# Two feed-forward stages: turned logits, a quiet GpSimd during routing, and early steps kept in SBUF

## Chip, cores and metric

One Trainium2 chip, 8 cores, the same program on each. A core handles one half of the tokens of one batch entry (4 entries of 1,024 tokens); in the first stage it computes all 1,024 tokens of its entry, from the attention on its own 512. The metric is the time of the slowest core in microseconds, the median of three runs. Engines: TensorE (PE), VectorE (DVE), ScalarE (ACT), GpSimd (POOL) and SyncE (SP), whose queue issues all transfers.

## The reference

```python
def ffn(x):                                  # x: tokens x 128
    scores = sigmoid(x @ gate_w.T)           # 64 experts
    sc = scores + gate_bias
    # 8 groups of 8 experts: sum of the two best of each, the best 4 groups stay
    # of what stays, the 8 best experts; weights = scores / their sum * 2.5
    y = 0
    for e in range(64):
        y += cw[:, e:e+1] * ((silu(x @ wg[e]) * (x @ wu[e])) @ wd[e])
    return y + (silu(x @ Ws_gate) * (x @ Ws_up)) @ Ws_down
x = x + 0.5 * ffn(layernorm(x))
x = x + attention(layernorm(x))              # 16 heads of 64, rotary positions
x = x + 0.5 * ffn(layernorm(x))
```

All of it is float32. The kernel computes every expert for every token and multiplies by the dense weights cw, which are zero for experts not chosen.

## The kernel before, in words

Three stages follow each other: feed-forward ("first stage", tiles = 8, two blocks of 512 tokens, subs = 2), attention, feed-forward ("second stage", tiles = 4, one block, subs = 1). The change touches the two feed-forward stages only, that is `ffn_stage`.

**Layout.** The hidden tiles are transposed: the hidden units of two experts (a pair) on the 128 partitions, 512 tokens along the free axis. A step k is one pair on one block; pair -1 is the shared expert. There are 66 steps in the first stage and 33 in the second. Each float32 product is made of three float32r matmuls (`split_product`, L478 to L480): high x high, low x high, high x low. A step is gate (3 matmuls), up (3), and down (3) into a PSUM bank that sums over all pairs. For that, the raw weights of a pair are split: ACT rounds to w_hi (L289), POOL subtracts to w_lo (L246; only in the first stage, the second finds w_lo in SBUF). The hidden tile h is split in the same way: ACT makes h_hi (L316), and POOL h_lo (L252); in the first stage DVE does every third one (L463).

**A normal step.** ACT: silu (L326). DVE: silu x routing weight (L391), then x up (L394). Then h_hi, h_lo, and three steps later (LAG) the down matmuls. The routing weight of a pair, spread over 64 partitions for each expert, comes from a matmul with a selector (`route`, L507) for the first pairs (ROUTED, a tuple indexed by subs - 1: 4 pairs in the first stage, 6 in the second); for the others SP loads it from a copy in DRAM, broadcast to partitions (cw_wide, four slots, L209).

**Head of a stage.** Layernorm on DVE; PE turns the normalized tiles; ACT and DVE make x_hi and x_lo; PE computes the logits with experts on partitions (L478 to L480 with gw_hi and gw_lo), ACT the sigmoid (L303), PE turns the scores back to tokens on partitions (`turn_scores`, L524), ACT copies them (L307). Ahead of x_hi, ACT waits for the constant twice and expands it into the selector (L295). POOL splits the gate weights once they have landed (L235, L237).

**Routing chain.** DVE then runs some thirty small dependent instructions, L398 (bias) to L437 (scale), each waiting for the one before: pairwise maxima and minima for the two best of a group (L402 to L410), the best groups (L414 to L423), masking (L426), the eight best experts (L428, L431), weights and sum (L433 to L437). L443 doubles the result, PE turns it (L474), ACT and DVE split it into cw (L336, L448) and ACT copies it for DRAM (L338). The first routing matmul needs all that.

**Early steps.** In the meantime PE runs gate and up of the first `early` steps (8 and 7). Of these the first `loose` steps (6 and 5: subs + 4) are taken out of PSUM: ACT stores silu and a copy of up in two-slot buffers, and POOL multiplies them (L261) into h (shared expert) or into no_weight, during DVE's chain. After the routing, `hidden` for them is one multiplication (L387), and DVE makes their low halves (L458).

**Queues.** Each engine runs in the order written. SP issues weights (load_pair, ring of 8 slots, L200) some pairs ahead; at n == lead it waits for cw to be stored in DRAM (L218), issues the first eight cw_wide loads (L209), and only then goes on with weights.

## Time and profile before

| what | us |
|---|---|
| median of three runs | 536.66 (535.05 to 536.99) |
| the profiled execution, whole | 535.09 |
| its span on the slowest core | 533.3 |
| span of the eight cores | 527.2 to 533.3 |
| PE busy in the span | 462.8 (87%) |
| DVE busy | 373.4 (70%) |
| ACT busy | 282.7 (53%) |
| POOL busy | 262.9 (49%) |
| mean granted PE clock on the slowest core | 0.933 of full |

The first stage takes about the first 177 us of the span, attention runs until 430, and the second stage fills the rest. A busy PE is one that has matmuls in its array; at half the granted clock it is busy as well, and a matmul takes nearly twice as long. Shares over the whole span mix stages with different limits, so the rows below are taken from the stretches around the change.

### The profile page before, as it was taken

What the parts mean: (1) busy time and instruction counts of PE and PEld (TensorE: products, weight loads), DVE (VectorE), ACT (ScalarE), POOL (GpSimd) and SP (SyncE); (2) the same over time, 40 slices, a digit from 0 to 9 for tenths busy, and PEclk for the clock granted to TensorE, in tenths of its full rate; (3) what the DMA queues carried; (4) which work ended last, traced back from release to release, by engine and by line L of the source; (5) the groups of instructions that cost most, each with busy time, mean ns of one, the idle gap of its engine ahead of it and who ended that gap; (6) DMA issues with size and microseconds to landing.
All of it is one profiled execution on the core that took longest, in us unless ns stands there. A gap on an engine that the chain in (4) does not pass through costs nothing. (4 is left out here: it accounts for less than half of the span.)

```text
span 533.3 us, 7020 instructions; the slowest of 8 cores (527.2 to 533.3 us)
## 1 busy us (share of the span) xinstructions
PE 462.8 (87%) x2166; PEld 293.2 (55%) x2166; DVE 373.4 (70%) x615; ACT 282.7 (53%) x462; POOL 262.9 (49%) x194
## 2 busy tenths in 40 slices
PE   0858999999999288699999999999999918789995
PEld 0535888888887165344444444444355415467884
DVE  4697777777777648978688878787741446856663
ACT  2745665666655434255555655555442237457772
POOL 1391666666654411338475656647462014146663
PEclk9996999999999669589999999999999958799998
DMA  6113966575440531210221212111010023299980
GB/s 178 36 44 89 235 169 179 166 179 139 135 119 1 140 94 31 58 46 24 51 45 47 57 38 56 40 46 36 22 21 0 21 78 107 52 237 198 196 152 22
DMA packets 32246, 47.80 MB, mean 90 GB/s; under 512 B 9488, under 2 KB 20752, under 8 KB 32080
## 3 DMA queue, kind: packets, MB, share of 16 engines
q1 hardware_dynamic: 32208, 47.34, 36.6%
q8 instruction: 18, 0.29, 0.2%
q14 instruction: 20, 0.16, 0.2%
HBM read 40.32 MB, written 0.68 MB: 77 GB/s over the span
## 5 line engine op out<-in xcount | busy, mean ns | idle before, releaser
L252 POOL TENSOR_TENSOR ffn_h_lo<-ffn_h,ffn_h_hi 128x512 fp32r<-128x512 f32 x71 | 91.7, 1292 | 83.4 <-ACT ffn_h_hi L316 83.4
L989 DVE TENSOR_REDUCE attn_mx<-attn_max 128x2 f32<-128x1024 f32 x60 | 73.1, 1218 | 32.0 <-PE attn_max L1131 31.9
L889 ACT ACTIVATE attn_p<-attn_st 128x1024 f32<-128x1024 f32 x64 | 65.5, 1024 | 55.7 <-PE attn_st L1163 55.3
L391 DVE TENSOR_TENSOR ffn_sgc<-ffn_bank,ffn_cw_wide 128x512 f32<-128x512 f32 x82 | 56.7, 692 | 46.6 <-ACT ffn_bank L326 42.5
L478 PE MATMUL ffn_bank<-ffn_x_hi,ffn_w_hi 128*128 128x512 f32 x192 | 76.8, 400 | 6.8 <-ACT ffn_up_sb L329 3.2
L326 ACT ACTIVATE ffn_bank<-ffn_bank 128x512 f32<-128x512 f32 x82 | 47.7, 582 | 57.8 <-PE ffn_bank L480 57.7
L479 PE MATMUL ffn_bank<-ffn_x_hi,w_lo 128*128 128x512 f32 x192 | 75.9, 395 | 0.0
L480 PE MATMUL ffn_bank<-ffn_x_lo,ffn_w_hi 128*128 128x512 f32 x192 | 75.3, 392 | 0.0
L1173 PE MATMUL attn_o_ps<-attn_p,attn_vp 128*64 128x512 f32 x256 | 69.0, 618 | 0.1
L316 ACT ACTIVATE ffn_h_hi<-ffn_h 128x512 fp32r<-128x512 f32 x99 | 61.9, 626 | 11.4 <-DVE ffn_h L387 6.1
L811 POOL TENSOR_TENSOR attn_acc_p<-attn_acc_p,attn_p 128x1024 f32<-128x1024 f32 x22 | 58.9, 2675 | 10.2 <-ACT attn_p L889 9.7
L394 DVE TENSOR_TENSOR ffn_h<-ffn_sgc,ffn_bank 128x512 f32<-128x512 f32 x88 | 60.4, 687 | 3.0
L800 POOL TENSOR_TENSOR attn_t<-attn_t,attn_rope 128x512 f32<-128x512 f32 x24 | 34.5, 1438 | 41.9 <-DMA attn_t<-attn_t 41.9
L478 PEld LDWEIGHTS ffn_bank<-ffn_x_hi,ffn_w_hi 128*128 128x128 f32 x192 | 36.0, 188 | 18.9 <-ACT ffn_w_hi L289 4.5
L478 PE MATMUL ffn_bank<-ffn_h_hi,ffn_w_hi 128*128 128x512 f32 x96 | 39.6, 412 | 2.4 <-POOL ffn_h_lo L252 2.4
L480 PEld LDWEIGHTS ffn_bank<-ffn_x_lo,ffn_w_hi 128*128 128x128 f32 x192 | 36.5, 190 | 8.6
L246 POOL TENSOR_TENSOR w_lo<-ffn_raw,ffn_w_hi 128x384 fp32r<-128x384 f32 x32 | 32.9, 1031 | 16.2 <-DVE ffn_h_lo L458 11.8
L479 PEld LDWEIGHTS ffn_bank<-ffn_x_hi,w_lo 128*128 128x128 f32 x192 | 36.1, 188 | 7.5
L479 PE MATMUL ffn_bank<-ffn_h_hi,w_lo 128*128 128x512 f32 x96 | 38.6, 402 | 0.0
L480 PE MATMUL ffn_bank<-ffn_h_lo,ffn_w_hi 128*128 128x512 f32 x96 | 38.1, 397 | 0.0
L808 POOL TENSOR_TENSOR attn_acc_p<-attn_p 128x1024 f32<-128x1024 f32 x8 | 19.0, 2380 | 38.0 <-PE attn_misc L1185 36.2
L1155 PEld LDWEIGHTS attn_st<-attn_q_hi,attn_k_hi 64*128 64x128 f32 x128 | 12.0, 184 | 43.8 <-issue 22.5
(195 smaller groups left out, 805.4 us busy)
## 6 DMA issues: line engine op xcount, KB each, us to landing
ffn_cw_wide<-routing SPq DMA_DIRECT2D x82, 256.0 KB, 4.4
ffn_raw<-in_w_pairs SPq DMA_DIRECT2D x64, 192.0 KB, 6.7
attn_t<-attn_t SPq DMA_DIRECT2D x96, 64.0 KB, 2.0
attn_rden<-softmax_sums SPq DMA_DIRECT2D x14, 128.0 KB, 3.2
attn_w_raw<-in_w_kq SPq DMA_DIRECT2D x8, 128.0 KB, 2.7
attn_rope<-in_rope SPq DMA_DIRECT2D x1, 1024.0 KB, 7.6
x_sb<-in_x SPq DMA_DIRECT2D x1, 512.0 KB, 5.3
attn_p<-in_w_v SPq DMA_DIRECT2D x1, 512.0 KB, 4.1
```

The costliest lines, as they stand in the source:

```text
L252: nc.gpsimd.tensor_tensor(h_lo[:, k % H_RING, :], h[:, k % H_RING, :], h_hi[:, k % H_RING, :].bitcast(F32), ALU.subtract).then_inc(lo_done, 1)
L316: nc.scalar.activation(h_hi[:, k % H_RING, :], h[:, k % H_RING, :], ACT.Copy).then_inc(hi_done, 1)
L326: nc.scalar.activation(dst, gate_ps[k % 2][:], ACT.Silu).then_inc(silu_done, 1)
L391: nc.vector.tensor_tensor(sgc[:, b, :], silu, factor, ALU.mult).then_inc(t_done, 1)
L394: nc.vector.tensor_tensor(h[:, k % H_RING, :], sgc[:, b, :], up_ps[b][:], ALU.mult).then_inc(h_done, 1)
L478: nc.tensor.matmul(out, hi, mov_hi, start=first, stop=False, **kw)
L479: nc.tensor.matmul(out, lo, mov_hi, start=False, stop=False, **kw)
L480: return nc.tensor.matmul(out, hi, mov_lo, start=False, stop=last, **kw)
L811: nc.gpsimd.tensor_tensor(acc_p[:], acc_p[:], slot(U, kb), ALU.add).then_inc(sum_pool, 1)
L889: nc.scalar.activation(p[:, g % RING, :, :], st[:], ACT.Exp, scale=HD ** -0.5).then_inc(exp_done, 1)
L989: nc.vector.tensor_reduce(mx[:, qt, :, kh], max_out(U, n)[:], AX.X, ALU.max).then_inc(max_read, 1)
L1173: last = nc.tensor.matmul(o_ps[i * HD:(i + 1) * HD, :], vp[:, kb, at:at + HD], p[:, g % RING, i, :], start=(kb == 0), stop=(kb == KB - 1))
```

## The change

The first entry of each tuple below is for the second stage (subs = 1), the second entry for the first stage.

- **Logits with tokens on partitions.** For each tile of 128 tokens, x_hi and x_lo are the stationary operand, and the gate weights move: three matmuls of 64 columns a tile, 12 per block of 512. The sigmoid of ACT then writes scores with tokens on partitions. `turn_scores` and the copy are gone.
- **Constants.** The load of twice comes after two weight blocks; its expansion into the selector is done by ACT after the early steps, ahead of cw. POOL's first wait takes in the shared weights (const_in 48). The input of the first stage comes in two transfers.
- **Early steps kept.** `loose` is 9 in the second stage and 10 in the first, and all early steps are loose: ACT writes silu and up to kept_sg and kept_up, one slot for each step. POOL waits until DVE has ended L437 (`picked`) and only then makes their products, in place.
- **Order.** After the routing, the steps come in the new `order`: the shared ones and two kept ones, and then new and kept ones in turn (10, 4, 11, 5, ... in the first stage; 9, 3, 10, 4, ... in the second). Rings and waits count by place in that order. Low halves of kept steps are DVE's; all new ones of the second stage stay with POOL.
- **Sizes.** Routed pairs: 12 in the second stage (before 6), 6 in the first (before 4). Weight slots: 12 in the second, 8 in the first. Weights are split 2 pairs ahead (AHEAD), before 2 x subs.

```diff
-SLOTS = 8
+SLOTS = (12, 8)
+AHEAD = 2
-LOOSE = (4, 4)
+LOOSE = (9, 10)
+LOOSE_FIRST = 2
-ROUTED = (6, 4)
+ROUTED = (12, 6)
...
-        loose = subs + waiting
-        early = loose + 2
-        ahead = 2 * subs
-        on_dve = lambda k: split and k >= loose and k % LOW_SHARE == 0
+        order = list(range(subs + LOOSE_FIRST))
+        waiting = list(range(subs + LOOSE_FIRST, loose))
+        for k in range(loose, steps):
+            order += [k] + waiting[:1]
+            waiting = waiting[1:]
+        place = {k: i for i, k in enumerate(order)}
+        on_dve = lambda k: k < loose or (split and k % LOW_SHARE == 0)
+        weighted = lambda k: place[k] + 1 - subs
+        choices = [k for k in order if 0 <= pair_of(k) < routed]
+        split_before = max(AHEAD, pair_of(loose - 1) + 1) if split else AHEAD
+        def splits_at(k):
+            if block_of(k):
+                return []
+            n = pair_of(k) + 1 + AHEAD
+            return [n] if split_before <= n < PAIRS else []
```

On SP:

```diff
-            sp.dma_start(sh_raw[:], dram["w_shared"]).then_inc(shared_in, 16)
-            sp.dma_start(twice[:], dram["twice"]).then_inc(twice_in, 16)
+            sp.dma_start(sh_raw[:], dram["w_shared"]).then_inc(const_in, 16)
-            lead = SLOTS + ahead
+            lead = slots + AHEAD
             for n in range(PAIRS + lead):
+                if n == 1:
+                    sp.dma_start(twice[:], dram["twice"]).then_inc(twice_in, 16)
```

On POOL:

```diff
+            def product(k):
+                pool.wait_ge(silu_done, k + 1)
+                pool.wait_ge(up_copied, k + 1)
+                nc.gpsimd.tensor_tensor(kept_sg[:, k, :], kept_sg[:, k, :], kept_up[:, k, :], ALU.mult).then_inc(loose_done, 1)
+            for n in range(split_before):
+                split_low(n)
+            pool.wait_ge(picked, 1)
+            for k in range(subs):
+                product(k)
+            for k in range(loose):
+                for n in splits_at(k):
+                    split_low(n)
+            for k in range(subs, subs + LOOSE_FIRST + 1):
+                product(k)
+            for k in range(loose, steps):
+                for n in splits_at(k):
+                    split_low(n)
+                if not on_dve(k):
+                    low_half(k)
+                after = subs + LOOSE_FIRST + 1 + k - loose
+                if after < loose:
+                    product(after)
```

On ACT:

```diff
+            for k in range(loose):
                 act.wait_ge(gate_done, k + 1)
+                nc.scalar.activation(kept_sg[:, k, :], gate_ps[k % 2][:], ACT.Silu).then_inc(silu_done, 1)
+                act.wait_ge(up_done, k + 1)
+                nc.scalar.activation(kept_up[:, k, :], up_ps[k % 2][:], ACT.Copy).then_inc(up_copied, 1)
...
+            act.wait_ge(twice_in, 16)
+            nc.scalar.activation(select[:], twice[:, 0:2 * routed].unsqueeze(2).broadcast_to([P, 2 * routed, F]),
+                                 ACT.Copy).then_inc(selected, 1)
```

On DVE:

```diff
+            def low_half(i):
+                k = order[i]
+                src = kept_sg[:, k, :] if k < subs else h[:, i % H_RING, :]
+                dve.wait_ge(hi_done, i + 1)
+                nc.vector.tensor_tensor(h_lo[:, i % H_RING, :], src, h_hi[:, i % H_RING, :].bitcast(F32), ALU.subtract).then_inc(lo_dve, 1)
...
+            for i in range(subs):
+                low_half(i)
+            for i in range(subs, steps):
+                hidden(i)
+                if i > subs and on_dve(order[i - 1]):
+                    low_half(i - 1)
```

On PE:

```diff
+                for i in range(BLOCK):
+                    toks, out = slice((BLOCK * g + i) * P, (BLOCK * g + i + 1) * P), logit_ps[g][:, i * E:(i + 1) * E]
+                    nc.tensor.matmul(out, x_hi[:, toks], gw_hi[:], start=True, stop=False)
+                    nc.tensor.matmul(out, x_lo[:, toks], gw_hi[:], start=False, stop=False)
+                    last = nc.tensor.matmul(out, x_hi[:, toks], gw_lo[:], start=False, stop=True)
...
+            for i in range(steps + LAG):
+                if i < steps:
+                    k = order[i]
+                    if k >= loose:
+                        gate(k)
+                    if k in choice_of:
+                        route(k)
+                    if k >= loose:
+                        up(k)
+                if i >= LAG:
+                    down(i - LAG)
```

## Rows read from the trace of the kernel before

**Rows 1.** The page: its head, and PE's busy tenths in 40 slices.
```profile
span 533.3 us, 7020 instructions; the slowest of 8 cores (527.2 to 533.3 us)
...
PE   0858999999999288699999999999999918789995
```

**Rows 2.** Stretches: busy us (instructions) of each engine, granted clock, DMA share, GB/s.
```profile
40.00:60.00 20.00, 17.95 (x65) 13.26 (x66) 15.88 (x25) 10.68 (x19) 5.29 (x5) 0.78 0.58 143
...
460.00:470.00 10.00, 9.64 (x29) 6.55 (x30) 8.84 (x14) 5.43 (x10) 2.11 (x2) 0.73 0.68 139
...
490.00:500.00 10.00, 10.00 (x44) 8.06 (x43) 6.64 (x10) 7.38 (x15) 5.96 (x6) 1.00 1.09 199
```

**Rows 3.** PE in time, first stage: start, us, line, out<-in, shape [idle before].
```profile
43.67 1.19 PE L507 MATMUL ffn_bank<-ffn_cw,ffn_select 128*128 128x512 f32 x2 [1.69 <-DVE ffn_cw L448]
...
50.41 0.47 PE L478 MATMUL ffn_bank<-ffn_x_hi,ffn_w_hi 128*128 128x512 f32 x1
...
174.62 0.50 PE L478 MATMUL ffn_bank<-ffn_h_hi,ffn_w_hi 128*128 128x512 f32 x1 [0.70 <-POOL ffn_h_lo L252]
...
175.18 0.39 PE L480 MATMUL ffn_bank<-ffn_h_lo,ffn_w_hi 128*128 128x512 f32 x1
```

**Rows 4.** PE in time, second stage.
```profile
459.89 1.22 PE L507 MATMUL ffn_bank<-ffn_cw,ffn_select 128*128 128x512 f32 x2 [1.42 <-DVE ffn_cw L448]
...
466.66 0.47 PE L478 MATMUL ffn_bank<-ffn_x_hi,ffn_w_hi 128*128 128x512 f32 x1
...
480.35 0.47 PE L478 MATMUL ffn_bank<-ffn_x_hi,ffn_w_hi 128*128 128x512 f32 x1 [2.96 <-DVE ffn_h L394]
...
528.09 0.40 PE L480 MATMUL ffn_bank<-ffn_h_lo,ffn_w_hi 128*128 128x512 f32 x1
```

**Rows 5.** The chain that ended last: start, us, what.
```profile
467.16 10.47 DMA ffn_raw<-in_w_pairs
```

**Rows 6.** DVE and POOL in time, routing chain of the first stage.
```profile
19.69 0.69 DVE L398 TENSOR_TENSOR ffn_sc<-ffn_scores,ffn_gate_bias 128x512 f32<-128x512 f32 x1 [4.28 <-ACT ffn_scores L307]
...
22.13 1.31 POOL L261 TENSOR_TENSOR ffn_h<-ffn_sg,ffn_up_sb 128x512 f32<-128x512 f32 x1 [5.95 <-ACT ffn_up_sb L329]
...
22.32 1.27 DVE L408 TENSOR_TENSOR ffn_top<-ffn_top 128x128 f32<-128x128 f32 x1
...
32.09 1.70 DVE L426 TENSOR_TENSOR ffn_sc<-ffn_sc,ffn_gmask 128x512 f32<-128x512 f32 x1
...
38.59 0.63 DVE L437 TENSOR_SCALAR ffn_wsum<-ffn_wsum 128x8 f32<-128x8 f32 x1
```

**Rows 7.** DVE in time, routing chain of the second stage.
```profile
444.82 0.42 DVE L398 TENSOR_TENSOR ffn_sc<-ffn_scores,ffn_gate_bias 128x256 f32<-128x256 f32 x1 [4.08 <-ACT ffn_scores L307]
...
447.19 0.19 DVE L406 TENSOR_TENSOR ffn_top<-ffn_top 128x32 f32<-128x32 f32 x1
...
447.42 1.17 DVE L407 TENSOR_TENSOR ffn_low<-ffn_low,ffn_top 128x32 f32<-128x32 f32 x1
...
456.86 0.17 DVE L437 TENSOR_SCALAR ffn_wsum<-ffn_wsum 128x4 f32<-128x4 f32 x1
```

**Rows 8.** POOL, ACT and PE in time, head of the second stage.
```profile
437.88 0.24 POOL L235 CAST ffn_gw_hi<-ffn_gate_w 128x64 fp32r<-128x64 f32 x1 [23.74 <-DMA ffn_gate_bias<-in_gate_bias]
...
438.69 0.84 ACT L295 ACTIVATE ffn_select<-ffn_twice 128x768 fp32r<-128x768 f32 x1 [5.30 <-DMA ffn_twice<-in_twice]
...
443.61 0.69 PE L524 MATMUL ffn_bank<-ident,ffn_scores_t 64*128 64x64 f32 x4
```

**Rows 9.** ACT in time, two early steps of the second stage.
```profile
447.82 0.60 ACT L326 ACTIVATE ffn_sg<-ffn_bank 128x512 f32<-128x512 f32 x1
...
449.19 0.62 ACT L326 ACTIVATE ffn_sg<-ffn_bank 128x512 f32<-128x512 f32 x1
```

**Rows 10.** Groups of instructions: out<-in, shape, count, busy us, mean ns, idle before.
```profile
L246 POOL TENSOR_TENSOR w_lo<-ffn_raw,ffn_w_hi 128x384 fp32r<-128x384 f32 x32 | 32.9, 1031 | 16.2 <-DVE ffn_h_lo L458 11.8 <-ACT ffn_w_hi L289 4.5
...
L463 DVE TENSOR_TENSOR ffn_h_lo<-ffn_h,ffn_h_hi 128x512 fp32r<-128x512 f32 x20 | 13.7, 683 | 0.0
```

More of the change, by code:

```diff
@@ L141, in ffn_stage @@
         cw_in = [sem(f"cw_in{s}") for s in range(CW_SLOTS)]
-        raw_in = [sem(f"raw_in{s}") for s in range(SLOTS)]
+        raw_in = [sem(f"raw_in{s}") for s in range(slots)]
         split_hi, split_lo = sem("split_hi"), sem("split_lo") if split else None
@@ L187, in _ @@
             if load_x is not None:
-                sp.dma_start(x_sb[:], load_x).then_inc(x_in, 16)
-            if load_x is not None:
+                for s in range(subs):
+                    rows = slice(s * BLOCK, (s + 1) * BLOCK)
+                    sp.dma_start(x_sb[:, rows, :], load_x[:, rows, :]).then_inc(x_in, 16)
                 sp.dma_start(ident[:], dram["ident"]).then_inc(ident_in, 16)
@@ L266, in _, with low_half @@
-            for n in range(pair_of(early - 1) + 1, ahead + 1):
-                split_low(n)
-            for k in range(subs, steps):
-                if k == loose:
-                    pool.wait_ge(lo_done, loose)
-                if k >= loose and not on_dve(k):
+                nc.gpsimd.tensor_tensor(kept_sg[:, k, :], kept_sg[:, k, :], kept_up[:, k, :], ALU.mult).then_inc(loose_done, 1)
+            def low_half(k):
+                i = place[k]
+                pool.wait_ge(hi_done, i + 1)
+                nc.gpsimd.tensor_tensor(h_lo[:, i % H_RING, :], h[:, i % H_RING, :], h_hi[:, i % H_RING, :].bitcast(F32),
+                                        ALU.subtract).then_inc(lo_done, 1)
@@ L482, in weights @@
             def weights(n):
-                return (w_hi[:, n % SLOTS, :], w_lo[:, n, :]) if n != SHARED else (sh_hi[:], sh_lo[:])
+                return (w_hi[:, n % slots, :], w_lo[:, n, :]) if n != SHARED else (sh_hi[:], sh_lo[:])
             def gate(k):
```

222 lines of the change are left out of this document (87 added, 135 removed).

## The prediction

> **What bounds the kernel now.** I read the page's head and slices first, then the stretches, then the instructions in order of time around both routing chains, and the chain that ended last. The cores lie within 6 us of each other, so the slowest speaks for all. In the slices PE is at 99 for most of both feed-forward stages; the holes are at the head of each [rows 1]. The stretches show the difference: around 50 and 465 us PE runs partly at the lower of its two levels (1.2 GHz; mean granted clock 0.78 and 0.73), while at 490 to 500 it is busy throughout at 2.4 [rows 2]. So a stage's time is its matmuls plus what PE loses. I call R the start of the first routing matmul (L507).
>
> First stage: 66 steps x 9 + 8 routing = 602 matmuls. At R = 43.67 it has done 54 (gate and up of eight steps, two downs). Until 50.41 it does 15 more. From there to the end of the last, 175.18 and its 0.23, it does 533 with two waits for POOL's low halves, together 1.5 (the second is shown): (175.4 - 50.41 - 1.5) / 533 = 0.232 us each. The ramp's 15 are worth 3.5, so 3.3 of its 6.74 are lost [rows 3]. Second stage: 33 x 9 + 6 = 303, of which 45 are done at R = 459.89; the ramp to 466.66 loses 3.3 again. Before 480.35 PE stood 3.1 us (the row's 2.96 of empty array and the last one's tail); 198 matmuls follow until 528.3, with 1.5 of waits: (47.95 - 1.5) / 198 = 0.235. Check: 459.89 + 258 x 0.235 + 3.3 + 3.1 + 1.5 = 528.4 [rows 4].
>
> **What sets R.** DVE's chain, L398 to L437. In the first stage it runs from 19.69 to 39.22. L408 takes 1.27 us and ends 0.15 after the POOL product that began at 22.13; L426 takes 1.70 where L398, as large, takes 0.69; L437 0.63 [rows 6]. The excess over the short forms in ten steps of it is 0.98 + 0.67 + 1.07 + 0.72 + 0.99 + 0.18 + 0.95 + 1.01 + 0.06 + 0.46 = 7.1, leaving 12.4. In the second stage, 444.82 to 457.03, it is 3.8: L407 1.17 against 0.19 for the step before it, L423 +1.05, L426 +1.03, L433 +0.7; that leaves 8.4 [rows 7]. What is stretched reads both inputs from SBUF or scales; steps with an input in PSUM (L391, L394, L387) keep 0.69 beside POOL.
>
> DVE's low halves in the steady part (L463) take 0.68 [rows 10], but stand where POOL rests. The Trainium skill, SBUF — State Buffer, section Who interferes with whom, says that a DVE instruction with two SBUF inputs and a GpSimd one that reads SBUF exclude each other for a whole instruction. By that rule every low half that the change gives to DVE can wait for POOL; the trace agrees for the chain, and for low halves it shows no meeting. By L463's 0.68 alone both ramps would be some 3 us shorter than by the rule.
>
> **The change, part by part.**
>
> *Head.* Second stage: ACT waits for twice until 438.69 and spends 0.84 on select, though PE's transposes ended at 435.3. Both leave this place. Next late is POOL's split of the gate weights, now 437.88; its wait will include the shared weights, issued at 430.99 and landed 7.4 later, 438.4. With 0.64 for L235 and L237 and 0.1 of signal the logits start at 439.15, not at 440.89: 1.75 [rows 8]. First stage: select was done before it mattered, so nothing; the input in two DMAs is one more issue of 0.45 for the same bytes, taken at nothing, at most 0.5 either way.
>
> *Logits.* A group's three matmuls at 0.43, sigmoid 0.59, four turns and a copy 0.38 become 12 matmuls of 64 columns and a sigmoid of 0.38. The trace has no such matmul. From below, at the low clock, L524 with 64 columns: four in 0.69 less 0.2 of tail, 0.12 each [rows 8]; from above L474 with 128 columns, four in 1.08, 0.235. I take 0.12, the same width. Second stage: 439.15 + 1.44 + 0.2 + 0.38 + 0.1 is a chain start of 441.1 or so, before 444.82. First stage: the second group starts at 16.0 and ends at 17.45, chain from 18.2, before 19.69. At 0.235 each, both stages are 1.4 later.
>
> *POOL rests.* In the first stage three w_lo (1.03 each) still fall into the chain; DVE gets one short step in per POOL instruction, so 3.1 - 0.7 = 2.4 is stretch. The chain ends at 18.2 + 12.4 + 2.4 = 33.0. In the second: 441.1 + 8.4 = 449.5. Then the early steps can be what is late. First stage: ACT starts at 19.35 with step 0, three weight splits and step 1 (3.2 us), then PE needs 1.4 per step: its ten end at 32.4, in time. R came 4.45 after L437's end; I keep that and add 0.6, because POOL's first product (1.29) wakes together with DVE's L443, which has both inputs in SBUF (bounds 0 and 1.3): R = 38.1, before 43.67. Second stage: ACT does silu, copy and split of a step in 1.37 (447.82 to 449.19) [rows 9]. From 442.5 (sigmoid's end and the 1.28 table load) it needs 0.97 + 0.82 + 8 x 1.37 = 12.75, and then select, now of 1,536 elements: 768 take 0.84 and 512 take 0.61, so 1.5. cw starts at 456.75, R 1.4 later at 458.15, before 459.89. Select leaves one path and lands on another, 7 us behind the chain's end.
>
> *Kept steps.* At R the first stage has done 60 matmuls of 606 (four routings more), the second 54 of 309 (six more). Left are 546 x 0.2317 = 126.5 and 255 x 0.235 = 59.9.
>
> *Ramps.* After R matmuls are 0.43 apart for 5.2 us in both stages, while 15 were wanted; now dense work stands there, and 5.2 x (1 - 0.232/0.43) = 2.4 is lost in each. First stage besides: POOL after the chain has two products, three w_lo, three products: 2.6 + 3.1 + 3.9 = 9.6, that is R + 4.6, and the first weighted step wants the third product near R + 1.8 and gets it at R + 2.7 to 4. Queued behind on DVE are hidden of all later steps; on PE routing 10 waits for it, then down 2 for its low half, which itself stands behind product 4. Taken down the order this costs PE 2.0. Mixed part, per kept and new step: PE 14 matmuls, 3.25; DVE 1.32 + 0.61 + 0.61 + 0.2 = 2.75; POOL 1.29 + 0.86 + 0.51 = 2.66. A low half on DVE waits 0.5 on average (POOL busy four fifths, half of 1.29). That just fits; stalls 1.1 and, without w_lo, 1.0. Lost: 5.5 and 3.4; bounds 2.4 in each, and double.
>
> *Weights, second stage.* The 3.1 us hole is the first raw block behind eight loads of cw_wide, 10.47 us to landing [rows 5]. With twelve slots this is block 15, issued about R + 7.3, landed 475.9; ACT wants it at step 13, after 58 matmuls, near R + 17.5 = 475.6. I leave 0.5 (bounds 0 and 3.1). Routing on twelve pairs drops three of thirteen groups of cw_wide, which the queue has no use for.
>
> **Sum.** First stage: 38.1 + 126.5 + 5.5 + 1.5 = 171.6, before 175.4: 3.8. Second: 458.15 + 59.9 + 3.4 + 0.5 + 1.5 = 523.4, before 528.4: 5.0. Attention and tails only shift. Together 8.8. Of the profiled run's 535.09 that leaves 526.3; the median of before is 1.57 above it, so I add that: **527.9**. Own range 525 to 531 (logits at 0.235 cost 2.8, the ramps 3 either way). Chance 0.52.
>
> **Rivals.**
> - *The ramps take half back*, 0.23: products late through the whole mixed part, or the raw hole stays. 3 to 6 us gained, 531 to 534. For it: 9.6 us queued on POOL. Against: 0.5 us spare per pair of steps on PE's side.
> - *No wait at all beside POOL*, 0.11: L463's 0.68 holds. 3 to 5 more gained: 522.5 to 525.
> - *No change*, 0.08: the chain shrinks but R is held by the early steps on PE and ACT (ten for eight, nine for seven), and the ramps eat the rest. 534 to 539.
> - *DVE's low halves become the bound*, 0.06: 12 in the first ramp and 9 in the second, each behind a whole 1.29: 27, less 6 of spare and 2 already booked: 19 on 528, 547. It decides from a mean wait of about 0.9 on. Against: one waits for one instruction, and POOL is free a fifth of the time.
>
> Under 0.5%, 2.7 us, a measurement of this kernel can't be told from none. Faster 0.86, same 0.08, slower 0.06. The range 522.5 to 534 holds the likeliest case and most of its neighbours.
>
> **What would show it.** The chain at its short forms, but for three steps of the first stage; R near 38 and 458; ACT's long select just ahead of cw in the second stage; POOL without a gap for 9.6 us after the chain; DVE low halves of 0.68 or stretched to a POOL end; no hole over 1 us near 475. It is wrong if 64-column matmuls cost over 0.24, or if PE is under nine tenths beyond the first 6 us after R.

## The result, and the profile after

The changed kernel takes 527.93 us (median of five runs, 526.57 the fastest), the kernel before beside it 535.05. The ratio is 0.9865, 95% interval 0.9839 to 0.989. One of the five, at 557.2, ran with a disturbed clock and is not in the ratio. Forecast were 527.9 and a range of 522.5 to 534; the gain was forecast at 8.8 us and measured at 7.1.

The page's head and PE's slices of the changed kernel, against [rows 1]:

```profile
span 526.1 us, 7104 instructions; the slowest of 8 cores (521.2 to 526.1 us)
...
PE   1979999999999378699999999999999928799995
```

The span is 7.2 us shorter. Of the first stage's hole the 5 in the third slice (26 to 39 us) has become a 7; in the second stage's the 7 in the 35th (447 to 460) stands as it did, and the 8 behind it is a 9. The same stretches as [rows 2], same columns (busy us and instructions of PE, PEld, DVE, ACT and POOL, then granted clock, DMA share, GB/s):

```profile
40.00:60.00 20.00, 19.65 (x75) 15.36 (x74) 15.99 (x25) 10.62 (x19) 16.53 (x14) 0.86 0.65 164
460.00:470.00 10.00, 10.00 (x41) 8.04 (x40) 7.82 (x13) 6.47 (x13) 5.11 (x4) 0.91 0.86 184
490.00:500.00 10.00, 10.00 (x44) 8.04 (x43) 6.39 (x11) 7.16 (x15) 6.43 (x5) 1.00 0.61 151
```

PE does 75 matmuls from 40 to 60 where it did 65, and 41 from 460 to 470 where it did 29; the steady stretch is as it was, 44.

PE in time, first stage, against [rows 3] (L528 is the routing matmul, L498 to L500 a product's three):

```profile
37.99 0.69 PE L528 MATMUL ffn_bank<-ffn_cw,ffn_select 128*128 128x512 f32 x2 [1.69 <-DVE ffn_cw L474]
...
45.30 0.47 PE L500 MATMUL ffn_bank<-ffn_h_lo,ffn_sh_hi 128*128 128x512 f32 x1
...
170.69 0.39 PE L500 MATMUL ffn_bank<-ffn_h_lo,ffn_w_hi 128*128 128x512 f32 x1
```

R is at 37.99 (was 43.67), the ramp at the lower clock ends at 45.3, and the last matmul ends at 170.92 (was 175.4): 4.5 gained. Second stage, against [rows 4] and [rows 8]:

```profile
435.95 0.24 POOL L251 CAST ffn_gw_hi<-ffn_gate_w 128x64 fp32r<-128x64 f32 x1 [25.44 <-DMA ffn_sh_raw<-in_w_shared]
...
436.64 0.42 PE L553 MATMUL ffn_bank<-ffn_gw_hi,ffn_x_hi 128*128 128x64 f32 x1 [5.01 <-POOL ffn_gw_lo L253]
436.88 0.40 PE L554 MATMUL ffn_bank<-ffn_gw_hi,ffn_x_lo 128*128 128x64 f32 x1
437.09 0.40 PE L555 MATMUL ffn_bank<-ffn_gw_lo,ffn_x_hi 128*128 128x64 f32 x1
...
439.22 0.77 PE L498 MATMUL ffn_bank<-ffn_x_hi,ffn_sh_hi 128*128 128x512 f32 x1
...
444.87 0.39 PE L499 MATMUL ffn_bank<-ffn_x_hi,w_lo 128*128 128x512 f32 x1
...
458.28 1.09 PE L528 MATMUL ffn_bank<-ffn_cw,ffn_select 128*128 128x512 f32 x2 [3.25 <-DVE ffn_cw L474]
...
461.73 0.46 PE L500 MATMUL ffn_bank<-ffn_x_lo,ffn_w_hi 128*128 128x512 f32 x1
...
520.89 0.40 PE L500 MATMUL ffn_bank<-ffn_h_lo,ffn_w_hi 128*128 128x512 f32 x1
```

A 64-column matmul takes a slot of 0.213 us (436.88 to 437.09), and the clock is low for the first twelve matmuls of 512 columns behind the logits. No hole is left near 475 (was 2.96). The stage's first instruction is the same in both kernels, before and then after:

```profile
430.15 0.87 DVE L62 BATCH_NORM_STATS2 ffn_scores<-x_sb 128x6 f32<-128x128 f32 x4 [0.30 <-PEq L609]
```

```profile
426.50 0.87 DVE L64 BATCH_NORM_STATS2 ffn_scores<-x_sb 128x6 f32<-128x128 f32 x4 [0.30 <-PEq L626]
```

So the stage runs from 426.5 to the end of its last product at 521.12: 94.6 us, where it took 98.2. R comes 31.8 us into it, where it came 29.7: on these two cores the second stage's R is later, and all of its gain lies behind R. POOL's first split waited for the shared weights; they stand in the chain that ended last, where [rows 5] has a pair block:

```profile
427.34 8.56 DMA ffn_sh_raw<-in_w_shared
```

DVE in the first stage's routing chain, against [rows 6], and what follows it; below it POOL:

```profile
18.62 0.69 DVE L422 TENSOR_TENSOR ffn_sc<-ffn_scores,ffn_gate_bias 128x512 f32<-128x512 f32 x1 [4.82 <-ACT ffn_scores L318]
...
22.10 0.94 DVE L431 TENSOR_TENSOR ffn_low<-ffn_low,ffn_top 128x64 f32<-128x64 f32 x1
23.07 0.94 DVE L432 TENSOR_TENSOR ffn_top<-ffn_top 128x64 f32<-128x64 f32 x1
24.04 0.95 DVE L434 TENSOR_TENSOR ffn_gs<-ffn_top,ffn_low 128x64 f32<-128x64 f32 x1
...
33.01 0.17 DVE L461 TENSOR_SCALAR ffn_wsum<-ffn_wsum 128x8 f32<-128x8 f32 x1
33.21 2.37 DVE L469 TENSOR_TENSOR ffn_tmp<-ffn_pick,ffn_wsum 128x512 f32<-128x512 f32 x2
...
38.43 2.15 DVE L394 TENSOR_TENSOR ffn_h_lo<-ffn_kept_sg,ffn_h_hi 128x512 fp32r<-128x512 f32 x2 [0.78 <-ACT ffn_h_hi L330]
41.83 0.69 DVE L411 TENSOR_TENSOR ffn_h<-ffn_kept_sg,ffn_bank 128x512 f32<-128x512 f32 x1 [1.25 <-POOL ffn_kept_sg L268]
```

```profile
33.26 3.45 POOL L268 TENSOR_TENSOR ffn_kept_sg<-ffn_kept_sg,ffn_kept_up 128x512 f32<-128x512 f32 x2 [8.35 <-DVE ffn_wsum L461]
36.67 3.37 POOL L261 TENSOR_TENSOR w_lo<-ffn_raw,ffn_w_hi 128x384 fp32r<-128x384 f32 x3
40.00 4.20 POOL L268 TENSOR_TENSOR ffn_kept_sg<-ffn_kept_sg,ffn_kept_up 128x512 f32<-128x512 f32 x3
```

The chain is stretched in three steps only and ends at 33.18. But POOL wakes with DVE's tmp, which takes 2.37 us for two; a pair of it undisturbed takes 1.30 (shown below). The group of DVE low halves of both stages, the steady part included, against L463's 683 ns in [rows 10]:

```profile
L394 DVE TENSOR_TENSOR ffn_h_lo<-ffn_h,ffn_h_hi 128x512 fp32r<-128x512 f32 x34 | 28.5, 839 | 0.1
```

In the second stage ([rows 7]) the chain runs unstretched from 439.93 to 448.39; what R waits for is ScalarE, here its last work before R:

```profile
455.13 0.51 ACT L307 ACTIVATE ffn_w_hi<-ffn_raw 128x384 fp32r<-128x384 f32 x1
455.54 1.47 ACT L343 ACTIVATE ffn_select<-ffn_twice 128x1536 fp32r<-128x1536 f32 x1
456.91 0.59 ACT L347 ACTIVATE ffn_cw<-ffn_bank 128x512 fp32r<-128x512 f32 x1
```

**All eight cores.** The slowest core of one execution also carries what was bad luck in it. This table has the median over the eight cores of each profiled execution, read from the same rows of every core's trace; its rows are the kernels of the next section. First stage: start of the chain, its length, R, end of the last product. Second stage, from its first layernorm instruction: gate(0), the first gate matmul of the shared step; clock, the first 512-column matmul at the upper clock; R; and the stage's length.

```
                     first stage                  second stage
              chain  length   R     end     gate(0)  clock   R     length
before         18.9   19.5   42.9  175.0     11.0    14.3   28.7    95.4
after          19.0   14.5   38.4  171.1     10.3    14.2   28.4    92.4
after, again   19.4   14.5   38.7  171.2      9.3    14.4   28.3    91.1
old logits     19.2   14.5   38.6  171.0      7.9    11.2   27.4    90.4
POOL works     19.8   15.0   40.4  172.3      9.3    14.4   28.2    91.1
kept first     19.6   14.5   39.0  174.7      9.6    14.5   28.4    93.4
raw kept       19.9   14.5   39.3  172.0      9.8    14.2   28.4    91.2
select on DVE  19.6   14.5   39.0  172.2      9.7    14.4   26.8    89.8
kept less      19.4   13.1   37.8  175.3     10.4    14.4   25.9    92.3
rest split     19.7   14.7   38.3  170.0      9.2    14.4   28.2    91.3
before, rest   19.1   12.4   47.6  179.1     10.6    13.8   33.9   100.5
logits of 256  19.5   14.5   38.8  171.2      9.9    11.4   27.5    90.5
combined       18.5   16.5   38.9  171.3      7.9    11.0   26.0    87.8
comb., tokens  19.7   14.7   38.7  170.3      9.2    14.4   26.7    89.9
```

Between the stages next to nothing moved: 254.9 us before, 254.3 after and 255.3 in the repeat (medians of the eight cores, which lie between 253 and 257). The chain's start differs by 1.2 to 2.6 us from core to core in every kernel (the input's landing), and "select on DVE", which leaves the first stage as it is, reads 133.6 from R to the end where the repeat reads 132.4. So a difference of ends of about 1 us between two rows need not be one of the kernels.

The table says where the gain is. In the first stage it is R: 42.9 to 38.4, with the chain starting no earlier (18.9 and 19.0) and 5.0 shorter; from R to the end the stage takes 131.8 before and 132.7 after. In the second stage it is not R, which moves by 0.3 (28.7 to 28.4), but what follows: 66.7 us from R to the end before, 63.8 after, 62.9 in the repeat. Counting what PE loses behind R to matmuls that start more than 0.46 us apart, the eight cores lose 3.5 to 7.0 us in the kernel before and 1.6 to 2.0 after. The hole of 3.1 near 475 was the largest of eight; the other seven had 2.1 or less there.

### The profile page after: what moved, and what is told of

The parts are those of the page before. It is cut to its first block and busy times, and to the rows that moved or that the text cites. A ratio compares the mean times of both kernels' runs of the same rounds, so it can differ in the third digit from the quotient of the medians.

```text
span 526.1 us, 7104 instructions; the slowest of 8 cores (521.2 to 526.1 us)
## 1 busy us (share of the span) xinstructions
PE 467.4 (89%) x2191; PEld 303.1 (58%) x2191; DVE 367.3 (70%) x616; ACT 286.8 (55%) x467; POOL 264.1 (50%) x193
## 5 line engine op out<-in xcount | busy, mean ns | idle before, releaser
L274 POOL TENSOR_TENSOR ffn_h_lo<-ffn_h,ffn_h_hi 128x512 fp32r<-128x512 f32 x62 | 80.1, 1293 | 63.1 <-ACT ffn_h_hi L330 63.1
L498 PE MATMUL ffn_bank<-ffn_x_hi,ffn_w_hi 128*128 128x512 f32 x192 | 77.6, 404 | 0.0
L499 PE MATMUL ffn_bank<-ffn_x_hi,w_lo 128*128 128x512 f32 x192 | 77.5, 403 | 0.0
L500 PE MATMUL ffn_bank<-ffn_x_lo,ffn_w_hi 128*128 128x512 f32 x192 | 76.3, 397 | 0.0
L415 DVE TENSOR_TENSOR ffn_sgc<-ffn_bank,ffn_cw_wide 128x512 f32<-128x512 f32 x72 | 49.7, 690 | 32.6 <-ACT ffn_bank L357 32.0
L330 ACT ACTIVATE ffn_h_hi<-ffn_h 128x512 fp32r<-128x512 f32 x96 | 60.0, 625 | 17.1 <-DVE ffn_h L418 11.9
L357 ACT ACTIVATE ffn_bank<-ffn_bank 128x512 f32<-128x512 f32 x72 | 41.9, 582 | 50.0 <-PE ffn_bank L500 49.8
L418 DVE TENSOR_TENSOR ffn_h<-ffn_sgc,ffn_bank 128x512 f32<-128x512 f32 x80 | 55.0, 687 | 2.9 <-PE ffn_bank L500 0.2
L817 POOL TENSOR_TENSOR attn_t<-attn_t,attn_rope 128x512 f32<-128x512 f32 x24 | 35.0, 1458 | 38.4 <-DMA attn_t<-attn_t 38.3
L500 PEld LDWEIGHTS ffn_bank<-ffn_x_lo,ffn_w_hi 128*128 128x128 f32 x192 | 37.4, 195 | 8.9
L498 PEld LDWEIGHTS ffn_bank<-ffn_x_hi,ffn_w_hi 128*128 128x128 f32 x192 | 37.0, 193 | 8.8 <-issue 0.2
L498 PE MATMUL ffn_bank<-ffn_h_hi,ffn_w_hi 128*128 128x512 f32 x96 | 38.4, 400 | 3.1 <-POOL ffn_h_lo L274 3.1
L500 PE MATMUL ffn_bank<-ffn_h_lo,ffn_w_hi 128*128 128x512 f32 x96 | 37.5, 391 | 0.0
```

The costliest lines, as they stand in the source:

```text
L274: nc.gpsimd.tensor_tensor(h_lo[:, i % H_RING, :], h[:, i % H_RING, :], h_hi[:, i % H_RING, :].bitcast(F32), ALU.subtract).then_inc(lo_done, 1)
L330: nc.scalar.activation(h_hi[:, i % H_RING, :], src, ACT.Copy).then_inc(hi_done, 1)
L357: nc.scalar.activation(dst, gate_ps[k % 2][:], ACT.Silu).then_inc(silu_done, 1)
L415: nc.vector.tensor_tensor(sgc[:, b, :], silu, factor, ALU.mult).then_inc(t_done, 1)
L418: nc.vector.tensor_tensor(h[:, i % H_RING, :], sgc[:, b, :], up_ps[b][:], ALU.mult).then_inc(h_done, 1)
L498: nc.tensor.matmul(out, hi, mov_hi, start=first, stop=False, **kw)
```

## The experiments

Each was timed in five rounds beside the kernel before, whose medians on the three chips were 537.52 (the repeat and kernels 1 to 3), 534.70 (kernels 4 to 7) and 536.95 (kernels 8 to 11). Of these chips the changed kernel ran on the first only, so on the other two a kernel is compared with it by its ratio to the kernel before, or by rows of all cores. Kernel 8 starts from the kernel before, all others from the changed one. "The rest" is POOL's wait for the picked scores.

**The changed kernel again.**

> The changed kernel itself, beside the others on the same chip: 527.9 within 1.5 us, and every row of its first trace within 0.3 us; R at 38.0 and 31.8 us into the second stage.

527.26 us, ratio 0.9828 (0.9793 to 0.9863). The first stage repeats, and R is at 28.3 into the second where 31.8 was expected: four of the eight cores have gate(0) at 9.2 after the stage's start and the latest at 11.5, where the first profile's slowest core had 12.7. That row of the first trace was one core's late landing. The load of the shared weights, issued 0.8 us into the stage on every core, lands 3.7 to 8.6 us after its issue in the first trace and 3.6 to 7.4 in this one. The kernel before's profiled core was a late one too (7.4 us to landing, of 3.8 to 7.4).

**1. Logits as before.** The three 512-column matmuls, sigmoid, transposes behind gate(0) and copy are put back:

```diff
-                for i in range(BLOCK):
-                    ...
-                    last = nc.tensor.matmul(out, x_hi[:, toks], gw_lo[:], start=False, stop=True)
+                split_product(logit_ps[g][0:E, :], gw_hi[:], gw_lo[:], x_hi[:, cols_of(g)], x_lo[:, cols_of(g)]).then_inc(logits_done, 1)
...
             for k in range(loose):
                 gate(k)
+                if k == 0:
+                    for g in range(subs):
+                        turn_scores(g)
                 up(k)
```

> The changed kernel with the logits as they were: experts on partitions, three matmuls of 512 columns per block, sigmoid, four small transposes per block behind gate(0), copy. Theory A (the 64-column matmuls cost as much as 256 columns and hold the PE clock low): first stage, the chain on DVE starts within 0.7 us of 18.6 and R stays at 38.0 within 0.7; the clock rises 3 us or more earlier (16 to 18.5 instead of 21.5); second stage, gate(0) starts near 438 instead of 439.2, the chain starts 0.6 us later (it has 7 us to spare) and R comes 2 to 3 us earlier, since ScalarE's early steps follow gate(0) and the clock; total 524.5 to 526.5. Theory B (the head as the prediction had it, two products and a turn saved on the path): chain later by 1 to 2 us in both stages, total 529 to 531.

526.51 us, ratio 0.9813 (0.9776 to 0.9851). PE in time, second stage, core 0 (L502 to L504 are a product's three matmuls, L551 the turns):

```profile
431.73 0.63 PE L504 MATMUL ffn_bank<-ffn_x_lo,ffn_gw_hi 128*64 128x512 f32 x1
432.16 0.63 PE L502 MATMUL ffn_bank<-ffn_x_hi,ffn_sh_hi 128*128 128x512 f32 x1
...
433.57 0.69 PE L551 MATMUL ffn_bank<-ident,ffn_cw_t 64*128 64x64 f32 x4
434.19 0.79 PE L502 MATMUL ffn_bank<-ffn_x_hi,ffn_sh_hi 128*128 128x512 f32 x1
...
435.11 0.40 PE L504 MATMUL ffn_bank<-ffn_x_lo,ffn_sh_hi 128*128 128x512 f32 x1
```

Theory A in kind, about a third of its size: gate(0) 1.3 us earlier, clock up 3.2 earlier, R 0.9 and the end 0.7 earlier against the repeat; first stage the same. ScalarE's steps, 1.4 us each, probably take up most of what PE gains; no kernel shows that by itself. The logits with tokens on partitions bought nothing in the first stage and cost some 0.7 in the second. The difference of the two medians, 0.75, is within what these runs can tell; the rows of the eight cores carry this verdict.

**2. POOL without the rest.**

```diff
-            pool.wait_ge(picked, 1)
```

> The changed kernel without POOL's wait for the picked scores: its products run as soon as ScalarE has copied. Theory A (POOL beside the chain stretches it, and the rest costs waits after it): first stage, the chain ends at 36 to 38 instead of 33.2, tmp takes 1.3 instead of 2.4, R at 40 to 41.5 instead of 38.0, but the DVE low halves after it wait for no product (1.8 us back); second stage, the chain is 2.5 to 4 us longer and R does not move, since ScalarE's early steps end later; total 528.5 to 530. Rival B (the rest costs nothing): total 532 to 534. Rival C (no stretch by POOL): R at 36.9, total 526 to 527.

528.20 us, ratio 0.9846 (0.9811 to 0.988). R is 20.4 to 20.7 us after the chain's start on every core, for 19.4 with the rest. From the chain's start to the end of the stage it is 152.2 for 151.8 in the repeat and 152.1 in the first trace, so behind R most of the 1.1 comes back, as theory A had it. Second stage: chain 11.5 instead of 8.5 and R unmoved. Theory A has one error: the first stage's chain grew by 0.5 us, not by 3 to 5. POOL, then DVE's tmp, core 2 (L268 the products, L468 tmp):

```profile
25.69 2.56 POOL L268 TENSOR_TENSOR ffn_kept_sg<-ffn_kept_sg,ffn_kept_up 128x512 f32<-128x512 f32 x2
28.78 1.39 POOL L261 TENSOR_TENSOR w_lo<-ffn_raw,ffn_w_hi 128x384 fp32r<-128x384 f32 x1 [0.53 <-ACT ffn_w_hi L306]
...
35.30 4.62 POOL L268 TENSOR_TENSOR ffn_kept_sg<-ffn_kept_sg,ffn_kept_up 128x512 f32<-128x512 f32 x3
```

```profile
34.51 3.04 DVE L468 TENSOR_TENSOR ffn_tmp<-ffn_pick,ffn_wsum 128x512 f32<-128x512 f32 x2
```

The two products fall on DVE's maxima and replacing, which read one tensor and keep their time; the later three fall on tmp, 3.04 for 1.30. So of the 4.6 us that R gained on the chain's start (24.0 before, 19.4 after) the rest is worth 1.1. The other 3.5 come from the remaining edits together. The likely cause is when POOL's work falls once the kept steps let it be late: on the profiled core before, six products, two low halves and six splits of POOL's fell into the chain, here two products and five or six splits. No kernel takes that edit alone.

**3. All kept steps first.** LOOSE_FIRST becomes the number of kept steps:

```diff
-        order = list(range(subs + LOOSE_FIRST))
+        first = loose - subs
+        order = list(range(subs + first))
...
```

> The changed kernel with all kept steps ahead of the first new one after the routing (no alternation). Theory A (kept steps want 1.7 us of POOL and 1.4 us of DVE against 0.9 us of PE each, so alone they leave PE idle): first stage, the eight kept steps behind the shared ones last until POOL's last product near 50.6, PE under 70 % busy from 38 to 50 and its clock low; end of the first stage 2 to 4 us later, of the second 1 to 2 us; total 531 to 534. Rival B (PE's work is conserved and the late part runs with less for the others): total within 1.5 us of 527.9.

531.30 us, ratio 0.9901 (0.9866 to 0.9935): theory A. R is where it was; from R to the end the first stage takes 135.7 us for 132.5 and the second 65.0 for 62.8. Stretches of 12 us from R on, core 0, of this kernel and of the changed one in its repeat (columns as in [rows 2]):

```profile
39.00:51.00 12.00, 8.55 (x22) 5.02 (x22) 9.72 (x12) 4.16 (x7) 12.00 (x9) 0.72 0.78 189
```

```profile
39.00:51.00 12.00, 9.57 (x39) 6.78 (x38) 9.91 (x13) 5.58 (x11) 10.27 (x9) 1.00 0.81 192
```

POOL is busy for all 12 us (eight products in a row from 41.1) and 22 of PE's matmuls fall in the stretch for 39. The clock is not the difference: in the changed kernel's first trace the same stretch has 0.73 and still 37 matmuls. Alternating is what makes ten kept steps affordable.

**4. Raw gate and shared weights kept in SBUF from the first stage.** The second stage loads only the bias of the three, and POOL splits at once:

```diff
-            sp.dma_start(sh_raw[:], dram["w_shared"]).then_inc(const_in, 16)
+            if split:
+                sp.dma_start(sh_raw[:], dram["w_shared"]).then_inc(const_in, 16)
...
-            pool.wait_ge(const_in, 48)
+            if split:
+                pool.wait_ge(const_in, 48)
```

> The changed kernel with the gate's and the shared weights kept in SBUF from the first stage, so that the second stage loads only the bias and POOL splits them at once. Theory A (the second stage's spread over the cores, gate(0) 9.2 to 12.7 us after its start, is the landing of the shared weights): gate(0) at 9.2 and R at 28.1 after the stage's start on every core, stage length 91.0 on all; on the cores that were there already nothing changes; total 1 to 2 us less, 525.5 to 527. Rival B (the spread is that of the pair weights or of the end of the attention): the spread of R stays, total as the changed kernel.

525.76 us, ratio 0.9848 (0.9812 to 0.9885). The spread is gone: gate(0) at 9.82 to 9.85 on all eight cores (9.2 to 12.7 in the changed kernel's first trace), stage lengths 91.0 to 92.0 (90.8 to 94.6). That is theory A for the spread. The median length is unmoved (91.2 for 91.1 in the repeat) and the ratio lies between the changed kernel's two, 0.9828 and 0.9865, so a gain in time is not shown. And the floor is 9.8 and not 9.2: POOL's splits now stand beside the layernorm (core 7, DVE then POOL):

```profile
429.05 0.83 DVE L69 TENSOR_SCALAR ffn_stat<-ffn_scores 128x4 f32<-128x4 f32 x1
```

```profile
428.86 0.99 POOL L257 TENSOR_TENSOR ffn_sh_lo<-sh_raw,ffn_sh_hi 128x384 fp32r<-128x384 f32 x1
```

L69 on four numbers takes 0.17 elsewhere; here it ends 0.03 us behind POOL's instruction.

**5. Select of the second stage on DVE, behind tmp.** ScalarE writes it in the first stage only:

```diff
-            act.wait_ge(twice_in, 16)
...
+            if subs > 1:
...
+            if subs == 1:
+                dve.wait_ge(twice_in, 16)
+                nc.vector.tensor_copy(select[:], twice[:, 0:2 * routed].unsqueeze(2).broadcast_to([P, 2 * routed, F])).then_inc(selected, 1)
```

> The changed kernel with select of the second stage written by DVE right behind tmp instead of by ScalarE after the early steps. Theory A (R hangs on ScalarE's early steps, its select of 1.5 us and cw, while DVE idles 7 to 8 us): R 1.4 us earlier in the second stage (26.7 on the cores with gate(0) at 9.2), stage 1 to 1.5 us shorter, total 525.8 to 526.5. Rival B (PE's early matmuls or the clock end as late): R moves by under 0.4, total as the changed kernel.

525.17 us, ratio 0.9835 (0.9794 to 0.9876). R at 26.6 where gate(0) is at 9.2, for 28.1: 1.5 earlier, stage 1.2 shorter. Theory A: in the second stage ScalarE sets R, and DVE, idle, does the copy (2.05 us where ScalarE takes 1.47) for nothing.

**6. Fewer early steps**, six for ten and seven for nine:

```diff
-LOOSE = (9, 10)
+LOOSE = (7, 6)
```

> The changed kernel with six early steps in the first stage instead of ten, and seven in the second instead of nine. Theory A (in the first stage R hangs on the DVE chain, so PE's early steps fill time that is lost otherwise; in the second R hangs on ScalarE's 1.4 us per early step, about what PE needs for one, so their number is nearly free): first stage, R at 38.0 unchanged, PE idle from about 28, end 3.5 to 5.6 us later; second stage, R 2.8 us earlier and the end within 0.8 us of before; total 531 to 533.5. Rival B (what the kept steps lose after R in products and low halves is worth what they fill): first stage within 1 us, total within 1 us of the changed kernel.

531.04 us, ratio 0.9933 (0.9905 to 0.996). R of the first stage 0.9 earlier (its chain is 1.4 shorter), its end 4 later; R of the second 2.9 earlier (25.2 for 28.1 where gate(0) is at 9.2), its end 1.1 later on two of the three cores where gate(0) is at 9.2 (92.0 and 92.1 for 91.0) and as before on the third. Theory A for the first stage: 24 matmuls fewer stand ahead of R. In the second the depth is worth at most about 1 us, and PE's waits behind R are 2.0 to 2.4 us, for 1.6 to 2.0 with nine steps. PE before R, core 0, this kernel and the repeat of the changed one:

```profile
20.00:38.00 18.00, 11.89 (x43) 8.86 (x42) 15.89 (x73) 12.05 (x22) 5.94 (x5) 0.88 0.04 11
```

```profile
20.00:38.00 18.00, 16.42 (x66) 12.92 (x64) 16.16 (x73) 16.20 (x31) 7.02 (x6) 1.00 0.10 22
```

**7. Shared products ahead of the rest, rest until tmp.**

```diff
-            pool.wait_ge(picked, 1)
             for k in range(subs):
                 product(k)
+            pool.wait_ge(cw_ready, subs)
```

> The changed kernel with the products of the shared steps ahead of POOL's rest, and the rest lasting until tmp is written instead of until the picked scores. Theory A (only DVE operations with two inputs in SBUF are stretched beside POOL; the products of the shared steps meet the maxima and the replacing, tmp is 2.4 us now for 1.3): chain on DVE no more than 0.8 us longer, tmp 1.3, R of the first stage 0.3 to 1.1 us earlier than 38.4, and the low halves of the shared steps wait for no product; first stage 0.5 to 2 us shorter, second unchanged, total 526 to 527. Rival B (any DVE operation is stretched beside POOL): chain 2 us longer, R at 39 or later, total as the changed kernel or above.

526.83 us, ratio 0.9852 (0.9817 to 0.9888). Chain 0.2 us longer, R 18.5 after its start for 19.4, end of the first stage 150.7 after it for 151.8 in the repeat and 152.1 in the first trace: 1.2 to 1.4 less. That alone is hardly more than two executions of one kernel differ by, but kernel 11 has the same edit and reads 150.1. Second stage unchanged. Theory A. DVE's tmp, core 0, with POOL at rest:

```profile
34.50 1.30 DVE L469 TENSOR_TENSOR ffn_tmp<-ffn_pick,ffn_wsum 128x512 f32<-128x512 f32 x2
```

**8. The kernel before with the rest alone**, ahead of all its products and the splits between them:

```diff
+            pool.wait_ge(picked, 1)
             for k in range(loose):
```

> The kernel before with nothing but the rest: POOL waits for the picked scores ahead of its first product. Theory A (the rest needs the kept steps: without them gate and up of the next early steps wait for POOL's products): first stage, the chain is 14.6 to 15 us instead of 19.5, but six products of 1.7 us and three or more splits stand behind it and PE's early steps with them; first routing matmul at 42 to 46, where it was 42.9; second stage, chain 8.5 us instead of 12.2, four or five products behind it, first routing matmul within 1.5 us of 28.7 after the stage's start; total 533 to 540. Rival B (the shorter chain is the gain and the kept steps are only its means): first routing matmul at 38.5 and total 528 to 530.

545.23 us, ratio 1.014 (1.008 to 1.0199): slower, beyond theory A's range. The chain is 12.4 us, which is what the prediction got by adding up its short forms, and R is at 47.6. PE stands for 9 us meanwhile (L482 gate's first matmul, L247 the low half of the weights):

```profile
35.23 0.77 PE L482 MATMUL ffn_bank<-ffn_x_hi,ffn_w_hi 128*128 128x512 f32 x1 [9.07 <-POOL w_lo L247]
```

So a shorter chain is no gain where PE's early steps hang on POOL. The second stage is longer as well, 100.5 for 95.4, with R 5.2 later; PE's waits behind R are 3.4 to 6.1 us, much as without the rest.

**9. Logits with 256 columns**, the gate weights repeated four times:

```diff
+                    wide_hi, wide_lo = (w[:].unsqueeze(1).broadcast_to([P, WIDE, E]) for w in (gw_hi, gw_lo))
...
-                    nc.tensor.matmul(out, x_hi[:, toks], gw_hi[:], start=True, stop=False)
...
+                    nc.tensor.matmul(out, x_hi[:, toks], wide_hi, start=True, stop=False)
...
```

> The changed kernel with the logits' moving operand repeated four times, so that each of the 36 matmuls moves 256 columns instead of 64 (outputs of later tiles overwrite the copies, the result is the same). Theory A (a 64-column matmul of this kind already costs what 256 columns cost): each 0.213 us as now, chain and gate(0) start unchanged, total within 1 us of the changed kernel; if the clock looks at columns it rises earlier behind the logits (at 18 to 20 instead of 22.9). Rival B (the 64-column matmul is held by its issue or its weight load of 0.2 us): 256 columns cost more, 0.25 to 0.43 each, chain 1 to 5 us later in the first stage, total 528 to 533.

526.59 us, ratio 0.9816 (0.9769 to 0.9864). First stage, core 3:

```profile
15.69 0.42 PE L556 MATMUL ffn_bank<-ffn_gw_hi,ffn_x_lo 128*128 128x256 f32 x1
15.90 0.32 PE L557 MATMUL ffn_bank<-ffn_gw_lo,ffn_x_hi 128*128 128x256 f32 x1
16.06 0.28 PE L555 MATMUL ffn_bank<-ffn_gw_hi,ffn_x_hi 128*128 128x256 f32 x1
16.18 0.28 PE L556 MATMUL ffn_bank<-ffn_gw_hi,ffn_x_lo 128*128 128x256 f32 x1
```

Matmuls of 256 columns start the same 0.21 us apart as those of 64 did, at the lower clock, and 0.12 at the upper. In the first stage the clock is up as gate(0) begins on seven of the eight cores (4.6 us after it in the changed kernel, 3.7 in its repeat; medians) and in the second stage at 11.4 for 14.4; R there is 26.9 where gate(0) is at 9.3, 1.2 earlier. Both numbers that theory A forecast came, the slot and the earlier clock; by what the clock is set is not shown. What holds 64 columns at the price of 256 stays open: each of these matmuls also loads new weights, the loads start 0.21 apart in both kernels, and a load that runs beside the matmul and takes as long would look the same.

**10 and 11. The edits together**: 1, 4 (with POOL's splits behind the normalised tokens), 5 and 7; and the same with the logits of the changed kernel.

> The changed kernel with four edits: logits as in the kernel before, select of the second stage by DVE, gate and shared weights kept in SBUF from the first stage (with POOL's splits behind the normalised tokens), products of the shared steps ahead of POOL's rest and the rest until tmp. If they add up: first stage ends at 170.0 instead of 171.1; second stage, gate(0) at 7.9, first routing matmul at 25.9 instead of 28.3, length 88.8 instead of 91 to 93 and the same on every core; total 522.5 to 524. If they overlap (ScalarE's early steps still hang on PE's clock or on the landing of the first pair): second stage 89.8, total 525.

> The combined kernel with the logits as in the changed kernel (tokens on partitions). If the logits' form costs what it did alone: first stage the same within 0.5 us, second stage 0.7 us longer (gate(0) at 9.2, first routing matmul at 26.6, length 89.6), total 523.3 to 524.8. Rival (with the select on DVE the later start of ScalarE's steps is hidden): total as the combined kernel.

523.54 us, ratio 0.9766 (0.972 to 0.9811), and 523.79, ratio 0.9764 (0.9709 to 0.9818). The changed kernel had 0.9865 and 0.9828, and its repeat's interval overlaps with these two; by the rows of all cores the two stages together are 3.2 us shorter than in the repeat for the first kernel and 2.1 for the second. In the combined one the second stage takes 87.8 us, gate(0) is at 7.93 and R at 26.03 on every core within 0.02. On six of the eight cores no matmul behind R is a slow one (20 in the first 5 us on core 0, for 13 to 15 otherwise), and these six take 87.8 us where the other two take 89.3: 1.5 of the 2.1 us between it and kernel 11. In the first stage gate(0) starts so early against the chain that the two shared products fall on its two-input steps, and the end comes no earlier (171.3, chain 16.5 for 14.7). Core 2, DVE, with POOL's products at 25.91 for 2.55 us:

```profile
26.07 1.22 DVE L440 TENSOR_TENSOR ffn_top<-ffn_top 128x64 f32<-128x64 f32 x1
27.33 1.22 DVE L442 TENSOR_TENSOR ffn_gs<-ffn_top,ffn_low 128x64 f32<-128x64 f32 x1
```

The old logits win 2.1 us in the second stage and lose 1.0 in the first; the times of the two kernels are the same within the noise.

## Why the prediction was right, and where it was not

In the first stage the mechanism held: R earlier behind a shorter chain, work moved ahead of it, a ramp of POOL-bound steps behind it that costs little because kept and new steps alternate. In the second stage the gain came, but not by way of R. The number, 527.9 for 527.93, is close by luck. The forecast was a gain of 8.8 us, and 7.1 was measured; the prediction took 526.3 for the profiled run and added 1.57 because the median of before stood that far above the profiled run. Beside the changed kernel, before had a median of 535.05, so nothing was to be added, and the 1.57 made up for the 1.6 that the gain fell short. The prediction also let the slowest core speak for all, since they lie within 6 us of each other; for the landings, the hole near 475 and the chain's start it did not. By its own terms, on the profiled cores:

- *First stage.* The chain's end, 33.0, came at 33.18, R, 38.1, at 37.99. The ramp loses 170.92 - 37.99 - 126.5 - 1.6 = 4.8 for 5.5. Gain 4.5 for 3.8. Three low halves and tmp were stretched and the third product was late, as said; but tmp alone lost 1.1, where the sum had 0.6. The forecast had the chain start 1.5 earlier (19.69 to 18.2). On the profiled cores it starts 1.1 earlier, but over all cores it does not move (18.9 and 19.0): what looks like a hit is another core's input.
- *Second stage.* Gain 3.6 for 5.0. R is 31.8 after the stage's start for 28.0 predicted and 29.7 before. (It stands at 458.28 where 458.15 was forecast, but that forecast left out that the stage would begin sooner, at 426.5 for 430.15.) The mis-sized terms are the head and the logits: the shared weights took 8.6 us to land for 7.4 (1.2), twelve matmuls took 0.213 us each for 0.12 (1.1), and the rest, some 1.5, lies in ScalarE's first steps, which follow a PE that is at the lower clock until 444.5. The kernel's repeat has R at 28.1 to 28.3 on the cores where the weights landed in time, so one late core looked worse than the kernel is; but 28.3 for 28.7 before is still no gain in R. What made the gain are the terms behind R: the hole near 475 went altogether (0.5 kept), and the ramp lost 62.8 - 59.5 - 1.6 = 1.7 for 3.4. Which edit did it is not isolated. It is not the number of kept steps (kernel 6) and not the rest (kernel 8), with which PE's waits behind R hardly change; the twelve slots, the twelve routed pairs, the splits two pairs ahead and the new order are left, and no kernel takes one of them alone in this stage but the order's alternation (kernel 3, 2.2 us).
- *64 columns at 0.12.* This step failed. It was read from L524, transposes of 64 columns; the truth lay near the other bound, 0.235 from L474. "It is wrong if 64-column matmuls cost over 0.24" was the right place to look. With 0.213 the turned logits are worth nothing: kernel 1 undoes them and is not slower.
- *POOL's rest.* The chain came out at the right length for partly the wrong reason. The sum gave the rest all of the 4.7 us between the two chains. Kernel 2 gives it 0.5 of chain and 1.1 of R; kernel 8 shows that alone it costs 8 us. That the buffers for kept steps gave the rest of R's gain is argued: with them PE and ScalarE need not wait for POOL's products. Shown is that four kept steps fewer cost the first stage 4 us (kernel 6).
- *Low halves on DVE.* 839 ns mean for 683 is 0.16 us each, but that mean mixes three places. In the first ramp, up to 60 us, nine, the two shared steps' included, average 0.86 (0.96 in the repeat), 0.18 and 0.28 of wait; in the steady part 0.91; in the second stage 0.71, or 0.03 of wait. The sum assumed 0.5 in both ramps, so this term was mis-sized, most of all in the second stage. The Trainium skill, SBUF — State Buffer, section Who interferes with whom, has a DVE instruction with two SBUF inputs and a GpSimd one that reads SBUF contend for one read port, so that one waits for the other. By that rule, the trace agrees: the pair at 38.43 takes 2.15 for 1.36, and L411 with an input in PSUM keeps 0.69. The rival of low halves that bind (0.06) was far off; it needed a mean wait of 0.9.
- *No change* (0.08) had one thing right: in the second stage the early steps on ScalarE hold R, which did not move, and kernel 5 shows 1.5 us for one instruction taken off it.

What stays open: which of the untested edits removed the waits behind R in the second stage, whether nine early steps there beat seven, and what decides on which cores of the combined kernel the clock falls at R: PE stood 2.14 to 2.19 us ahead of it on all eight, and in kernel 11, where it stood 1.88, the clock fell on all eight.

## What to carry to other kernels

Before giving an engine a rest, look at which of its neighbour's instructions it meets and at what stands queued behind it: here the rest was worth the stretch of a few two-input instructions (kernel 2: 1.1 us of R), and without the kept steps it cost 8 us (kernel 8). Price a narrow matmul by a row of the same kind and data, not by a transpose of the same width. Read one point (R, a landing) on all cores before booking it: the slowest core's R was 3.5 us off the median of the repeat. And look where a stage's gain sits before naming its cause: a total that comes out right can have been won at another place.

## What the runs showed of the hardware

- Matmuls of this fp32r data, each with its own weight load, start the same 0.213 us apart with 64 moving columns (436.88 to 437.09) as with 256 (kernel 9), both at 1.2 GHz. Transposes of 64 columns in the kernel before were 0.12 apart.
- The clock came up later behind the 64-column matmuls. First stage, medians of eight cores, from the start of gate(0) to the first fast 512-column matmul: 3.1 to 5.0 us in the nine profiled executions with these logits (4.6 in the first), nothing with 256 columns (kernel 9), 2.2 with the old 512 columns (kernel 1). On the changed kernel's core 0 the first logit matmul is at 12.79 and the first fast one at 21.75: nine microseconds at the lower level.
- One 192 KB load, issued at the same point of the stage on all eight cores, landed 3.7 to 8.6 us after its issue (changed kernel, first trace).
- A DVE TENSOR_SCALAR of four numbers, one tensor in, is held 0.66 us by POOL (kernel 4), while MAX8 (0.65 us for eight) and the replacing ran beside POOL's products unstretched (kernel 2). The page of the Trainium skill named above counts tensor_scalar among the operations that can take the shared ports; by that rule, the trace agrees.
